# Splitting the q and k features into fp32r parts before they are turned, in a linear-attention tower on one core

**Profile.** One profiled execution on the slowest core, in us unless ns is written; L12 is line 12 of the kernel. 1 busy time (PEld: TensorE's weight loads), 2 busy tenths in 40 slices (PEclk: granted clock), 3 DMA queues, 4 the chain that ended last, 5 costly groups with the idle time before them and its releaser, 6 DMA issues.

```text
span 411.1 us, 8832 instructions
## 1 busy us (share of the span) xinstructions
PE 384.1 (93%) x3280; PEld 335.4 (82%) x3280; DVE 309.6 (75%) x639; ACT 181.0 (44%) x386; POOL 89.5 (22%) x137
## 2 busy tenths in 40 slices
PE   3288999999999999999999999999999999999995
PEld 1177788988799888988799788998789887998794
DVE  3648876789847996689939897489957898358993
ACT  2137565624535343544445345453446345352220
POOL 5810130005300341005300143004400013000331
PEclk9999999999999999999999999999999999999997
DMA  6600010001010010101010010100010000100002
GB/s 196 202 3 3 0 54 2 0 2 55 2 53 0 17 41 0 51 0 53 0 51 0 0 53 0 51 0 26 26 41 10 0 0 0 53 2 2 1 7 96
DMA packets 8260, 11.82 MB, mean 29 GB/s; under 512 B 1050, under 2 KB 6960, under 8 KB 8240
## 3 DMA queue, kind: packets, MB, share of 16 engines
q1 hardware_dynamic: 6288, 5.94, 4.3%
q0 software_dynamic: 1536, 4.33, 3.6%
q10 hardware_dynamic: 416, 1.28, 1.0%
HBM read 7.36 MB, written 4.19 MB: 28 GB/s over the span
## 4 chain that ended last, share of the span: by engine, by line
PE 89%; DVE 4%; POOL 3%; issue 1%; ACT 1%; DMA 1%; DVEq 0%; SPq 0%
PE ps L366 83%; PE ps L413 4%; DVE y L858 3%; POOL emb L298 2%; PE ps L392 2%; DMA idx_sb<-in_idx 1%; ACT k_group L660 1%; POOL k_group L330 0%; POOL q_group L330 0%; DVE y_lo L866 0%; DVE wqkv_lo L972 0%; ACT y_hi L660 0%; POOL ln_rstd L323 0%; DVE ln L845 0%; PE ps L397 0%
## 5 line engine op out<-in xcount | busy, mean ns | idle before, releaser
L929 DVE TENSOR_TENSOR wts<-ps,cst 128x512 f32<-128x512 f32 x128 | 82.0, 682 | 5.2 <-PE ps L366 5.1
L366 PE MATMUL ps<-wo_hi,at_hi 128*128 128x256 f32 x256 | 73.7, 288 | 0.0
L660 ACT ACTIVATE at_hi<-ps 128x512 fp32r<-128x512 f32 x64 | 38.2, 597 | 79.9 <-PE ps L366 79.2
L320 POOL TENSOR_TENSOR ln_ve<-ln_mv,cst 128x2 f32<-128x2 f32 (+1 forms) x33 | 7.3, 222 | 299.8 <-DVE ln_mv L850 299.8
L366 PE MATMUL ps<-wo_lo,at_hi 128*128 128x256 f32 x256 | 72.2, 282 | 0.0
L366 PE MATMUL ps<-wo_hi,at_lo 128*128 128x256 f32 x256 | 72.1, 282 | 0.0
L660 ACT ACTIVATE V<-ps 128x352 f32<-128x352 f32 (+1 forms) x96 | 43.2, 452 | 63.9 <-PE ps L366 63.8
L366 PE MATMUL ps<-wts,V 128*64 128x128 f32 x1024 | 70.0, 279 | 0.0
L366 PE MATMUL ps<-wqkv_hi,y_hi 128*128 128x352 f32 x192 | 67.2, 350 | 1.7 <-DVE y_lo L866 1.7
L366 PEld LDWEIGHTS ps<-wts,V 128*64 128x64 f32 x1024 | 54.6, 137 | 16.0 <-issue 13.4
L366 PE MATMUL ps<-wqkv_lo,y_hi 128*128 128x352 f32 x192 | 62.5, 326 | 0.0
(11 more groups left out here) (83 smaller groups left out, 594.5 us busy)
## 6 DMA issues: line engine op xcount, KB each, us to landing
out_h<-outb SPq DMA_DIRECT2D x7, 512.0 KB, 2.8
V<-in_wqkv ACTq DMA_DIRECT2D x1, 1056.0 KB, 5.0
outb<-in_wo SPq DMA_DIRECT2D x1, 1024.0 KB, 7.8
emb<-in_table,idx_cur POOLq DMA_INDIRECT x32, 2.8
raw_ff<-in_wff SPq DMA_DIRECT2D x1, 256.0 KB, 2.7
out_h<-outb SPq DMA_DIRECT2D x1, 256.0 KB, 2.1
out_h<-outb SPq DMA_DIRECT2D x2, 128.0 KB, 1.7
cst<-in_consts ACTq DMA_DIRECT2D x1, 198.5 KB, 2.7
```

The lines of the kernel that those rows point to most:

```text
L320: nc.gpsimd.tensor_tensor(ln_ve[which][:, c], ln_mv[which][:, c, 1], cols[0], ALU.add).then_inc(s_ve[which], 1)
L366: return nc.tensor.matmul(*args, skip_group_check=True, **kw)
L660: return nc.scalar.activation(dst, src, ACT.Copy)
L929: tt(wts[:, c % 2, g * HG:(g + 1) * HG, :], ps[:, 5 + n % 2, :].rearrange("p (h t) -> p h t", t=P), causal.unsqueeze(1).to_broadcast([P, H ...
```

**Old kernel.**

- time, median of 3: 412.62 us
- span of the profiled execution: 411.1 us
- TensorE matmul busy: 384.1 us, 93%
- TensorE weight load busy: 335.4 us, 82%
- VectorE busy: 309.6 us, 75%
- ScalarE busy: 181.0 us, 44%
- GpSimd busy: 89.5 us, 22%
- TensorE on the chain that ended last: 89%
- granted clock, 111.6 to 256 us (three batches): 1.00

**Task.**

```python
def _L0_tok_ref(x, W, lora_A, lora_B):
    return W[x] + jnp.einsum('dr,rbs->bsd', lora_B, lora_A[:, x]) * 2.0

def _L0_attn_ref(query, W_Q, W_K, W_V, W_O):           # H=16 heads, V has 64 per head
    q = jnp.tanh(jnp.einsum('btd,hdo->btho', query, W_Q)) * (PI / 4)
    k = jnp.tanh(jnp.einsum('btd,hdo->btho', query, W_K)) * (PI / 4)
    V = jnp.einsum('btd,hde->bthe', query, W_V)
    cos_k, sin_k, cos_q, sin_q = jnp.cos(k), jnp.sin(k), jnp.cos(q), jnp.sin(q)
    heads = cos_q * jnp.cumsum(cos_k * V, axis=1) + sin_q * jnp.cumsum(sin_k * V, axis=1)
    denom = cos_q * jnp.cumsum(cos_k, axis=1) + sin_q * jnp.cumsum(sin_k, axis=1) + EPS
    return jnp.einsum('deh,bthe->btd', W_O, heads / denom)

def _L0_ffn_ref(h, W, b, lora_down, lora_up, down_aux, up_aux):
    w2 = up_aux @ (lora_up @ (lora_down @ down_aux))
    return jnp.einsum('bsi,oi->bso', h, W) + b + jnp.einsum('bsi,oi->bso', h, w2)

h = _L0_tok_ref(x, ...)                                # x: 8 x 512 token ids, table 50257 x 256
h = h + _L0_attn_ref(_layernorm(h), ...)
h = h + _L0_ffn_ref(_layernorm(h), ...)                # output 8 x 512 x 256, fp32
```

**Modification.** The features are split while tokens are still on partitions. For k, VectorE writes the rounded feature twice and the remainder twice into `k_parts`; for q, rounded and remainder alternate in `q_parts`. Both are fp32r. The transposes become fp32r matmuls against an fp32r identity, and ScalarE copies their result to `k_mix` and `q_mix`; VectorE's two passes that made these are gone. The k sums are worked out from high and low parts, each by fp32r matmuls. The plain fp32 copies `k_rep`, which the state product still reads, are made by GpSimd. The diff, without the naming of semaphores:

```diff
@@ -35,6 +35,7 @@
 G = 4
 HG = H // G
 FEAT = 2
+PARTS = 2
 R = 8
 COPIES = 4
 QKV = HE + 2 * H
@@ -142,8 +143,10 @@
         prod = sb("prod", [P, C, H * FEAT])
         den, rden = sb("den", [P, C * H]), sb("rden", [P, C * H])
         fqn = sb("fqn", [P, C, H * FEAT])
-        k_rep, q_rep = sb("k_rep", [P, C, P]), sb("q_rep", [P, C, P])
-        round_hi = sb("round_hi", [P, T], F32R)
+        k_rep = sb("k_rep", [P, C, P])
+        k_parts, q_parts = (sb(f"{n}_parts", [P, C, G, COPIES, HG * FEAT], F32R) for n in ("k", "q"))
+        tri, one, eye = (sb(n, [P, P], F32R) for n in ("tri", "one", "eye"))
+        round_hi = sb("round_hi", [P, D], F32R)
         k_mix, q_mix = sb("k_mix", [P, T]), sb("q_mix", [P, T])
         k_group = sb("k_group", [P, G, T], F32R)
         q_group = sb("q_group", [P, G, T], F32R)
...
@@ -312,6 +317,15 @@
                                         bias_sb[:, :].unsqueeze(1).to_broadcast([P, c.stop - c.start, D]),
                                         ALU.add).then_inc(s_h2b, 1)
 
+            def k_copies(b):
+
+                pool.wait_ge(s_fk, done(b, 1, 1))
+                src = fk[:, :, :].rearrange("p c (g x) -> p (c g) x", g=G).unsqueeze(2)\
+                    .to_broadcast([P, C * G, COPIES, HG * FEAT])
+                nc.gpsimd.tensor_tensor(k_rep[:, :, :].rearrange("p c (g n x) -> p (c g) n x", g=G, n=COPIES),
+                                        src, ones[:, 0:HG * FEAT].unsqueeze(1).unsqueeze(1)
+                                        .to_broadcast([P, C * G, COPIES, HG * FEAT]), ALU.mult).then_inc(s_krep, 1)
+
             def norm_rstd(which, b, pair):
 
                 pool.wait_ge(s_mv[which], done(b, 2, pair + 1))
@@ -336,6 +350,7 @@
 
             def run(b):
                 fixed = b.reg is None
+                k_copies(b)
                 if not (fixed and b.fixed == BATCHES - 1):
                     norm_rstd(0, b + 1, 0)
                     norm_rstd(0, b + 1, 1)
@@ -386,10 +401,10 @@
                               start=(k == 0), stop=True)
                 last.then_inc(s_low, 1)
 
-            def turn(dst, src):
+            def turn(dst, copies):
 
                 for c in range(C):
-                    last = nc.tensor.transpose(dst[:, c * P:(c + 1) * P], src(c), ident)
+                    last = mm(dst[:, c * P:(c + 1) * P], copies(c), eye[:, :], start=(c == 0), stop=(c == C - 1))
                 return last
 
             def turn_a(b):
@@ -456,22 +471,29 @@
 
             def k_sums(b):
 
-                pe.wait_ge(s_fk, done(b, 1, 1))
-                mm(sums_ps, causal, fk[:, :, :].rearrange("p c n -> p (c n)"), start=True, stop=False)
+                if b.reg is None and b.fixed == 0:
+                    pe.wait_ge(s_rounded, 1)
+                pe.wait_ge(s_klo, done(b, 1, 1))
                 n = H * FEAT
+                sums = sums_ps.rearrange("p (c g x) -> p c g x", c=C, g=G)
+                for part in range(PARTS):
+                    mm(sums, tri[:, :], k_parts[:, :, :, PARTS * part, :], start=(part == 0), stop=False)
                 for c in range(C - 1):
                     later = C - 1 - c
-                    last = mm(sums_ps[:, (c + 1) * n:C * n].rearrange("p (c n) -> p c n", n=n), ones,
-                              fk[:, c, :].unsqueeze(1).to_broadcast([P, later, n]), start=False, stop=(c == C - 2))
+                    for part in range(PARTS):
+                        last = mm(sums[:, c + 1:C, :, :], one[:, :],
+                                  k_parts[:, c, :, PARTS * part, :].unsqueeze(1).to_broadcast([P, later, G, HG * FEAT]),
+                                  start=False, stop=(c == C - 2 and part == PARTS - 1))
                 last.then_inc(s_cumk, 1)
 
             def turn_k(b):
-                pe.wait_ge(s_krep, done(b, 1, 1))
-                turn(kt_ps, lambda c: k_rep[:, c, :]).then_inc(s_ktp, 1)
+
+                pe.wait_ge(s_klo, done(b, 1, 1))
+                turn(kt_ps, lambda c: k_parts[:, c, :, :, :].rearrange("p g n x -> p (g n x)")).then_inc(s_ktp, 1)
 
             def turn_q(b):
-                pe.wait_ge(s_qrep, done(b, 1, 1))
-                turn(qt_ps, lambda c: q_rep[:, c, :]).then_inc(s_qtp, 1)
+                pe.wait_ge(s_qlo, done(b, 1, 1))
+                turn(qt_ps, lambda c: q_parts[:, c, :, :, :].rearrange("p g n x -> p (g n x)")).then_inc(s_qtp, 1)
 
             def weights(b, c, g):
 
@@ -504,6 +526,8 @@
 
                 if c > 0:
                     pe.wait_ge(s_stm, done(b, C - 1, c))
+                else:
+                    pe.wait_ge(s_krep, done(b, 1, 1))
                 for g in range(G):
                     last = mm(state_ps[32 * g:32 * (g + 1), :], k_rep[:, c, 32 * g:32 * (g + 1)],
                               V[:, c, g * HG * E:(g + 1) * HG * E], start=(c == 0), stop=True,
@@ -688,6 +712,14 @@
                     act.wait_ge(*mixed_before)
                 copy(round_hi[:, 0:src.shape[1]], src).then_inc(ready, 1)
 
+            def k_mixed(b):
+                act.wait_ge(s_ktp, done(b, 1, 1))
+                copy(k_mix[:, :], kt_ps).then_inc(s_kmix, 1)
+
+            def q_mixed(b):
+                act.wait_ge(s_qtp, done(b, 1, 1))
+                copy(q_mix[:, :], qt_ps).then_inc(s_qmix, 1)
+
             def k_groups(b):
                 act.wait_ge(s_kmix, done(b, 1, 1))
                 act.wait_ge(s_gzero, 1)
@@ -732,6 +764,9 @@
             nc.scalar.activation(rden[:, 0:1], cst[:, 0:1], ACT.Silu)
             act.wait_ge(s_lb2, 1)
             copy(round_hi[:, 0:D], lb2).then_inc(s_lbhi, 1)
+            copy(tri[:, :], causal)
+            copy(one[:, :], ones)
+            copy(eye[:, :], ident).then_inc(s_rounded, 1)
             act.wait_ge(s_low, 1)
             copy(low1[0:4, :], low_ps[0:4, 0:D]).then_inc(s_lowc, 1)
             act.wait_ge(s_low, 2)
@@ -766,9 +801,9 @@
                     v_copy(b, N_THIRDS - 1)
                 features(b)
                 left(0)
-                hi_of_turned(kt_ps, (s_ktp, done(b, 1, 1)), s_khi, (s_ast, done(nxt if not last else b, 1, 1)))
+                k_mixed(b)
                 left(1)
-                hi_of_turned(qt_ps, (s_qtp, done(b, 1, 1)), s_qhi, (s_kmix, done(b, 1, 1)))
+                q_mixed(b)
                 left(2)
                 k_groups(b)
                 left(3, 4)
@@ -866,12 +901,18 @@
                 tt(lo[:, :, t], turned_part(which, b, c), hi[:, :, t].bitcast(F32),
                    ALU.subtract).then_inc(s_ylo[which], 1)
 
-            def k_copies(b):
+            def parts_of(dst, src, places, hi_ready, hi_done, lo_ready):
+
+                hi, lo = (dst[:, :, :, i, :].rearrange("p c g n x -> p (c g) n x") for i in places)
+                src = src[:, :, :].rearrange("p c (g x) -> p (c g) x", g=G).unsqueeze(2)\
+                    .to_broadcast([P, C * G, COPIES // PARTS, HG * FEAT])
+                nc.vector.tensor_copy(hi, src).then_inc(hi_ready, 1)
+                dve.wait_ge(hi_ready, hi_done)
+                tt(lo, src, hi.bitcast(F32), ALU.subtract).then_inc(lo_ready, 1)
+
+            def k_split(b):
                 dve.wait_ge(s_fk, done(b, 1, 1))
-                nc.vector.tensor_copy(
-                    k_rep[:, :, :].rearrange("p c (g n x) -> p (c g) n x", g=G, n=COPIES),
-                    fk[:, :, :].rearrange("p c (g x) -> p (c g) x", g=G).unsqueeze(2)
-                    .to_broadcast([P, C * G, COPIES, HG * FEAT])).then_inc(s_krep, 1)
+                parts_of(k_parts, fk, (slice(0, 2), slice(2, 4)), s_khi, done(b, 1, 1), s_klo)
 
             def q_over_den(b):
 
@@ -889,22 +930,7 @@
                 tt(flat(fqn).rearrange("p (n f) -> p n f", f=FEAT), flat(fq).rearrange("p (n f) -> p n f", f=FEAT),
                    rden[:, :].unsqueeze(2).to_broadcast([P, C * H, FEAT]), ALU.mult).then_inc(s_fqn, 1)
                 dve.wait_ge(s_fqn, done(b, 1, 1))
-                nc.vector.tensor_copy(
-                    q_rep[:, :, :].rearrange("p c (g n x) -> p (c g) n x", g=G, n=COPIES),
-                    fqn[:, :, :].rearrange("p c (g x) -> p (c g) x", g=G).unsqueeze(2)
-                    .to_broadcast([P, C * G, COPIES, HG * FEAT])).then_inc(s_qrep, 1)
-
-            def k_to_mix(b, first):
-                dve.wait_ge(s_khi, done(b, 1, 1))
-                if not first:
-                    dve.wait_ge(s_kgrp, done(b + -1, 1, 1))
-                stack(k_mix[:, :], round_hi[:, :], kt_ps, lo_k).then_inc(s_kmix, 1)
-
-            def q_to_mix(b, first):
-                dve.wait_ge(s_qhi, done(b, 1, 1))
-                if not first:
-                    dve.wait_ge(s_qgrp, done(b + -1, 1, 1))
-                stack(q_mix[:, :], round_hi[:, :], qt_ps, lo_q).then_inc(s_qmix, 1)
+                parts_of(q_parts, fqn, (slice(0, 4, 2), slice(1, 4, 2)), s_qhi, done(b, 1, 1), s_qlo)
 
             def q_heads(b):
                 dve.wait_ge(s_qmix, done(b, 1, 1))
@@ -1012,12 +1038,10 @@
                 if not last:
```

(11 more changed lines are left out.)

**Predicted.** The prediction took TensorE to bound the kernel. Per batch, 0.6 us wait for the k split plus 0.1 for q minus 0.16 for returns is 0.54 us, times 8 is 4.3, so 417 us, range 411.5 to 426.

**Effect.** Slower: a run takes 5.9% more time than it did.

The changed kernel takes 436.86 us (median of four executions, 435.82 to 437.29) against 412.38 us for the kernel before in the same session: a ratio of 1.0588, 95% interval 1.0574 to 1.0602. It is 24.5 us slower.

A forecast was written before the change was run, and what follows sets the result against it.

The forecast's parts named there:

- TensorE bounds the kernel, and the sums would wait for the split: At the k sums: TensorE, busy 93% of the span, waits for rounding copy and subtraction, 0.6 us new per batch.
- GpSimd's copies lie off the path: GpSimd's copies of k add nothing to the path; running beside the split they may slow it, no size given.
- Narrow fp32r matmuls keep the pace of fp32, and returns from fp32 to fp32r are saved: At sums and turns: 0.10 us per matmul as before, two returns of 0.08 us saved, minus 0.16 us per batch.
- The rival of the prediction: At sums and turns: 128 columns take 0.23 us instead of 0.10, 1.5 us more per batch, about 428 us.
- the other one: At sums and turns: narrow fp32r records take 0.06 us, giving back 0.6 us per batch, 410.5 us; chance of faster 0.17.
- The slower rival: At sums and turns: narrow fp32r at 0.23 us instead of 0.10, 1.5 us more per batch, about 428 us.
- The longer split of q is mostly covered: Ahead of the turn of q: split 0.3 us longer, mostly covered by projection matmuls; 0.1 us per batch allowed.

**Why the prediction was wrong.**

**What happened.** The kernel became 24.5 us slower (412.4 to 436.9 us), where 4.6 was forecast and at most 14 allowed for. The profiled executions differ by 23.9 us. About 13 us are TensorE waiting for the split of k, 1.61 us in each of eight batches. About 2 us are longer sums and turns. About 9 us are stretches at half clock behind the sums, in six batches of eight (1.4 us in each steady one, 2.2 in the first). The main cause is that wait, together with the clock it took along: with GpSimd's copy of k moved behind the split, and nothing else changed, the kernel took 421.4 us, so 15.5 of the 24.5 us come from the copy and the subtraction running side by side.

**TensorE bounds the kernel, and the sums would wait for the split: right.** The prediction said that TensorE reached the sums only 0.14 us after the features were there, so that a rounding copy and a subtraction put between them become a wait, of 0.6 us. With the copy out of the way the wait of the split alone was 0.67 us per batch, 5.4 us in all. The two instructions were priced at 0.27 and 0.42 us and took 0.29 and 0.43.

**GpSimd's copies lie off the path: the step that failed.** Nothing waits for their result, and that much was right. But the copy starts on the same event as the split, at 126.18 us against 126.14, lasts 1.37 us, and VectorE's subtraction with its two inputs in SBUF took 1.37 us beside it and 0.43 us without it. The rounding copy, with one input, was not slowed (0.29 us both ways). The prediction named the neighbourhood as a risk and gave it no price; it was worth 0.94 us on the path in each batch, 7.5 us. The Trainium skill says in "GPSIMD Engine Reference", section "8. Key points", that GpSimd shares its SBUF interfaces with VectorE and that they contend for instructions "in a 2-port perf mode or with two SBUF inputs". For the subtraction the trace agrees (1.37 against 0.43 us); whether the rounding copy ran in such a mode the trace doesn't show. The same happened to a second instruction once the copy was moved: with the copy behind the split and the sums early again, in fp32, the denominator of q, with two SBUF inputs, took 0.65 us beside the copy and 0.23 without it.

**The clock: not in the prediction at all.** The kernel before ran at a granted clock of 0.994 to 1.000. In the changed one the projection matmuls behind the turns stood 0.21 us apart instead of 0.12 for some 3.3 us in a steady batch, at a granted clock of 0.51, the lower of the two levels, 1.2 GHz. It costs 1.4 us per batch that has it (50.65 against 49.26 us). Ahead of it TensorE had stood idle for 1.45 us on the record (1.73 from start to start) and then run the narrow fp32r sums. Neither alone was enough. With 1.54 us from start to start ahead of fp32 sums and transposes, no batch of the old kernel fell (424.9 us, clock 0.992 to 1.000). With fp32r sums behind a wait of 1.49 us, five of eight fell (433.1 us, 0.971 to 0.975). With that wait kept and only the sums put back to fp32, no batch in the trace fell (427.2 us, 0.990 to 0.998). With fp32r sums and a recorded wait of only 0.51 us, no batch in the trace fell either (421.4 us, 0.987 to 1.000). The Trainium skill, in "TensorE: Matmul & The Clock Gate", section "What's actually happening", says that the gate follows how busy the array has been recently. The runs agree that idle time bears on it (421.4 against 433.1 us), and show beside it that the kind of matmul behind the idle time does too. Why two batches of eight kept the clock with the same wait and the same work stays open.

**Narrow fp32r matmuls keep the pace of fp32, and returns from fp32 to fp32r are saved: right for the sums, mis-sized for the rest.** Forecast was minus 0.16 us per batch, 0.08 for each of two returns. At full clock the sums took 0.92 instead of 0.81 us, but fp32 sums held behind a wait of 1.49 or 1.54 us took 0.91 too: this 0.1 us belongs to the wait, not to fp32r. The turn of k took 0.47 instead of 0.39, the turn of q 0.50 instead of 0.35, and only 0.02 to 0.03 us came back on each return. So the turns cost 0.17 us per batch where 0.16 was to be won. With the sums it is 0.27 by the length of a batch, 2.2 us in all. The rival of the prediction, that 128 columns take 0.23 us as fp32r, is ruled out: a turn's matmul took 0.12. So was the other one, 0.06. The slower rival was also added up short: at 0.13 us more for each of the sixteen narrow matmuls it gives 2.1 us per batch and about 434 us, not 1.5 and 428.

**The longer split of q is mostly covered: right, but narrowly.** Splitting q takes VectorE 0.3 us longer than copying it did, and those 0.3 us were all there was to spare. Before, q was ready at 123.10 us and its turn started at 123.40; with GpSimd's copy moved behind the split of k, q was ready at 127.12 us and its turn started at 127.17. With the sums early again, in fp32 (417.7 us), the turn of q came 0.44 us late in each batch, because the denominator ahead of the split took 0.42 us longer beside GpSimd's copy. That kernel was 4.9 us slower than before; about 3.5 us of it are this wait and 1.4 us the turns. So it was not measured whether an early split that is clear of every collision loses more than the turns cost. What the change had to win is small all the same: no time came back in that kernel for VectorE's two passes behind the turns, which the change saved.

**What to carry to other kernels.**

Before work is moved to an engine that "has time", look at what starts on the same event and is on the path: a GpSimd copy that nobody waited for stretched a 0.43 us VectorE subtraction to 1.37 us, and letting the copy wait for that subtraction gave back 15.5 us of 24.5. Look again after moving the copy, as it may land on the next instruction of the path: in one run here it did, for 0.42 us a batch. Where TensorE reads an operand 0.14 us after it is made, as here, nearly all of a step put between shows in every round of the loop (0.67 us for a split of 0.75). And where a change puts a wait on TensorE, read the granted clock behind it: here a new wait of 1.61 us cost another 1.4 us in each steady batch that lost its clock.

**What the runs showed of the hardware that was not expected.**

- VectorE's fp32 subtraction of 256 elements with two SBUF inputs: 424 to 426 ns alone, 1366 to 1373 ns beside a GpSimd tensor_tensor of 512 elements, which took 1364 to 1372 ns there and 1267 to 1283 ns when it ran behind the subtraction. Rounding copies of 256 elements, started 0.04 us ahead of it: 293 to 295 ns, as without it. The denominator (64 elements, two SBUF inputs): 601 to 666 ns beside it, 224 to 228 ns without it.
- An fp32r matmul against a 128-column identity took 0.12 us a piece at full clock, the fp32 transpose it replaced 0.09 to 0.10.
- Eight narrow matmuls took 0.81 us in fp32 right behind other matmuls, and behind a wait 0.91 in fp32 and 0.92 in fp32r.
- Waits of 1.5 us from start to start ahead of fp32 sums left the clock at 0.990 to 1.000; the same wait ahead of narrow fp32r sums brought it to 0.971 to 0.975.
